# Low parts of the staged weight chunks on VectorE instead of GpSimd, with the staging steps spread out

**Trace summary.** How to read it: one execution, slowest core, us unless ns; L and a number is a source line. 1 busy time by engine, 2 the same in 40 slices (tenths; PEclk the granted TensorE clock), 3 DMA queues, 4 the chain that set the end, 5 groups by cost and what they waited for, 6 DMA issues and landing times.

```text
span 3101.3 us, 41616 instructions; the slowest of 8 cores (3071.9 to 3101.3 us)
## 1 busy us (share of the span) xinstructions
PE 2822.4 (91%) x15485; PEld 1518.5 (49%) x15485; DVE 1004.3 (32%) x1323; ACT 791.6 (26%) x1246; POOL 1045.1 (34%) x704
## 2 busy tenths in 40 slices
PE   5999967888888888389999999999999999799998
PEld 2444435666566654244445444444554545344443
DVE  4333325555544437212112121111211112122408
ACT  4343424444443443111111111111111111111110
POOL 2555546444333445512222222222222222123223
PEclk9999988999999999699999999999999999899999
DMA  7898986766667664471421521322312121333307
GB/s 250 279 292 287 289 272 196 231 229 216 214 213 215 197 186 149 150 277 62 143 69 55 202 91 62 122 83 69 142 63 68 55 68 55 109 106 112 136 28 258
DMA packets 168325, 488.26 MB, mean 157 GB/s; under 512 B 43456, under 2 KB 43584, under 8 KB 164672
## 3 DMA queue, kind: packets, MB, share of 16 engines
q1 hardware_dynamic: 98464, 299.40, 29.8%
q0 software_dynamic: 54720, 131.73, 13.0%
q10 hardware_dynamic: 14944, 54.47, 5.3%
HBM read 750.19 MB, written 175.64 MB: 299 GB/s over the span
## 4 chain that ended last, share of the span: by engine, by line
PE 64%; DMA 14%; issue 6%; DVE 5%; POOL 5%; ACT 3%; ACTq 1%; SPq 0%; DVEq 0%; POOLq 0%
DMA wr_scr<-XS 8%; PE pb L326 5%; PE pb L327 5%; PE pb L328 5%; PE pb L660 4%; PE pb L665 4%; PE pb L662 4%; PE pb L625 4%; PE pb L627 4%; PE pb L626 4%; PE pb L628 4%; PE pb L629 4%; PE pb L632 4%; POOL XS L1359 3%; PE pb L602 2%
## 5 line engine op out<-in xcount | busy, mean ns | idle before, releaser
L1359 POOL TENSOR_TENSOR XS<-XS 128x1024 bf16<-128x1024 f32 x192 | 419.6, 2195 | 528.0 <-ACT XS L1112 527.5
L326 PE MATMUL pb<-XW,R 128*128 128x256 bf16 (+1 forms) x1152 | 341.0, 296 | 93.7 <-ACT XW L1178 41.5
L1399 POOL DMA_INDIRECT R<-wr_scr,XC x158 | 156.9, 993 | 611.4 <-PE pb L632 598.1
L327 PE MATMUL pb<-XW,R 128*128 128x256 bf16 (+1 forms) x1152 | 341.0, 296 | 0.0
L328 PE MATMUL pb<-XW,R 128*128 128x256 bf16 (+1 forms) x1152 | 340.8, 296 | 0.0
L1022 DVE TENSOR_TENSOR XW<-pb,XW 128x512 f32<-128x512 f32 x79 | 54.7, 692 | 781.0 <-ACT XW L1327 781.0
L1112 ACT CAST XS<-XS 128x1024 bf16<-128x1024 f32 x192 | 199.0, 1044 | 290.6 <-DMA wr_scr<-XS 279.0
L625 PE MATMUL pb<-R,XW 128*128 128x512 bf16 x632 | 240.7, 381 | 10.6 <-DMA R<-wr_scr,XC 8.5
L660 PE MATMUL pb<-XS,XW 128*128 128x512 bf16 x632 | 240.2, 380 | 6.6 <-DMA XS<-wr_scr,XC 6.4
L1327 ACT ACTIVATE XW<-pb 128x512 f32<-128x512 f32 x79 | 47.2, 598 | 777.2 <-PE pb L629 777.2
L627 PE MATMUL pb<-R,XW 128*128 128x512 bf16 x632 | 241.0, 381 | 0.0
(11 more groups left out here) (183 smaller groups left out, 4691.0 us busy)
## 6 DMA issues: line engine op xcount, KB each, us to landing
XS<-w SPq DMA_DIRECT2D x192, 512.0 KB, 6.1
wr_scr<-XS SPq DMA_DIRECT2D x192, 512.0 KB, 7.6
y_scr<-XW SPq DMA_DIRECT2D x79, 512.0 KB
XS<-ws SPq DMA_DIRECT2D x24, 512.0 KB, 4.0
XW<-x ACTq DMA_DIRECT2D x16, 512.0 KB, 6.4
xT_scr<-XW ACTq DMA_DIRECT2D x16, 512.0 KB, 4.2
XW<-xT_scr ACTq DMA_DIRECT2D x8, 1024.0 KB, 11.6
R<-x ACTq DMA_DIRECT2D x16, 512.0 KB, 3.2
```

What stands on the lines that cost most here:

```text
L326: pe.matmul(out, sh, mh, start=first, stop=False)
L327: pe.matmul(out, sh, ml, start=False, stop=False)
L1359: gp.tensor_tensor(out=lo, in0=win[n % 3], in1=hi, op=ALU.subtract).then_inc(sem["gp_wlo"], 1)
```

**Old kernel.**

| what | value |
|---|---|
| time, median of 3 (lowest to highest) | 3108.32 us (3105.82 to 3112.27) |
| profiled execution: its own time | 3103.07 us |
| profiled execution: span of the slowest core (all cores) | 3101.3 us (3071.9 to 3101.3) |
| busy share: TensorE, VectorE, ScalarE, GpSimd | 91%, 32%, 26%, 34% |
| 100 to 400 us, by 100 us: TensorE busy; DMA share | 94.06, 94.11, 94.41 us; 0.90, 0.89, 0.92 |
| 600 to 1100 us, by 100 us: TensorE busy | 86.32, 87.79, 87.86, 82.77, 87.68 us |
| 600 to 1100 us, by 100 us: granted clock | 0.95, 0.95, 0.95, 0.93, 0.95 |
| 600 to 1100 us, by 100 us: VectorE busy | 51.84, 47.51, 50.78, 50.69, 51.99 us |
| TensorE waits for VectorE at L749, 100 to 450 us | 22.5 us in 10 waits |
| ScalarE waits at L1112 for stores to DRAM, 520 to 1120 us | 118.4 us in 58 waits |

**Computes.**

```python
q, k, v = x @ Wq + bq, x @ Wk + bk, x @ Wv + bv      # 1024 wide, 16 heads
q, k = elu(q) + 1, elu(k) + 1
attn = q @ (k^T v)                                   # by head
h = layernorm(x + (sigmoid(x @ Wg + bg) * attn) @ Wo + bo)
scores = softmax(h @ gate_w.T)                       # 2 of 4 groups, then 4 of 16 experts
y = sum over chosen e of c[e] * (silu(h @ w1[e]) * (h @ w3[e])) @ w2[e]
z = (silu(h @ ws1) * (h @ ws3)) @ ws2
out = layernorm(h + y + z)
```

**Patch.** VectorE makes the low parts of the first 238 chunks, GpSimd those of the last 18, which come beside the routing. The places in the programs of ScalarE and VectorE at which chunks are staged are new; their number for each tile and group stays. The waits of TensorE for a chunk's low part go to VectorE's semaphore.

```diff
-NVE = 16
-def gp_count(kind, c):
-    return AT[(kind, c)] - NVE + 1
+NVE = NSTAGE - PRE_H - 8
...
 # TensorE: the same for "wo", "ws1"
-                        pe.wait_ge(sem["gp_wlo"], gp_count(kind, c))
+                        pe.wait_ge(sem["ve_wlo"], AT[(kind, c)] + 1)
...
 # VectorE
-            def stage_lo(n):
-                hi, lo = stage_split(n)
-                ve.wait_ge(sem["se_whi"], n + 1)
-                ve.tensor_tensor(out=lo, in0=win[n % 3], in1=hi,
-                                 op=ALU.subtract).then_inc(sem["ve_wlo"], 1)
+            chunk = 0
+            def stage_lo(count=1):
+                nonlocal chunk
+                for n in range(chunk, chunk + count):
+                    hi, lo = stage_split(n)
+                    ve.wait_ge(sem["se_whi"], n + 1)
+                    ve.tensor_tensor(out=lo, in0=win[n % 3], in1=hi,
+                                     op=ALU.subtract).then_inc(sem["ve_wlo"], 1)
+                chunk += count
...
                 ve.tensor_scalar(out=t1b, in0=kf, scalar1=0.0, scalar2=None,
                                  op0=ALU.min).then_inc(sem["ve_kmin"], 1)
+                stage_lo(3 if t == 0 else 2)
...
                                         op1=ALU.add).then_inc(sem["ve_kk"], 1)
+                stage_lo(1)
...
                                  op=ALU.subtract).then_inc(sem["ve_kl"], 1)
+                stage_lo(4 if t == 0 else 2)
...
                                  op=ALU.subtract).then_inc(sem["ve_vl"], 1)
+                if t:
+                    stage_lo(PRE_A - 5)
...
                     if ec >= 2:
                         q_lo(n - 2)
+                    if cc == 0:
+                        stage_lo(2 if ec < 4 else 1)
+                    elif ec in ((1, 2, 4, 5, 7) if cc < NCH - 1 else (1, 3, 5, 7)):
+                        stage_lo(1)
...
                     if pr:
                         a_lo(n - 1)
+                    if cc in (0, NCH - 1) or pr % 2:
+                        stage_lo(1)
...
+                if cc:
+                    stage_lo(8 if cc == NCH - 1 else 2)
                 ln_sums(2 * cc)
                 ln_h(2 * cc)
+                if 0 < cc < NCH - 1:
+                    stage_lo(3)
                 ln_sums(2 * cc + 1)
...
 # ScalarE
             for t in range(NT):
-                if t == 0:
-                    stage_hi(3)
+                stage_hi(3 if t == 0 else 2)
...
-                stage_hi(4 if t == 0 else PRE_A - 1)
+                stage_hi(4 if t == 0 else 2)
                 se.wait_ge(sem["ve_vpre"], 2 * t + 2)
                 se.copy(out=vv[t % 2][:, 0:1024], in_=vf).then_inc(sem["se_vh"], 1)
+                if t:
+                    stage_hi(PRE_A - 5)
...
-                    elif cc < NCH - 1 or ec < 4:
+                    elif ec in ((1, 2, 4, 5, 7) if cc < NCH - 1 else (1, 3, 5, 7)):
                         stage_hi(1)
...
-                    if cc in (0, NCH - 1) or ec < 6:
+                    if cc in (0, NCH - 1) or ec % 2:
                         stage_hi(1)
...
-                if cc == NCH - 1:
-                    stage_hi(8)
+                if cc:
+                    stage_hi(8 if cc == NCH - 1 else 2)
                 ln_sd(2 * cc)
...
                 store_h(2 * cc)
+                if 0 < cc < NCH - 1:
+                    stage_hi(3)
...
 # GpSimd
-            stage_lo(8 + PRE_A * (NT - 1))
             gp.wait_ge(sem["ld_bob"], 16)
             for cc in range(NCH):
-                stage_lo((12, 8, 8, 8, 8, 8, 8, 4)[cc])
                 add_bias(2 * cc)
                 add_bias(2 * cc + 1)
-                stage_lo((8, 6, 6, 6, 6, 6, 6, 16)[cc])
```

More of the change, by code:

```diff
@@ L461, in tile_o @@
                     if m == 0:
-                        pe.wait_ge(sem["gp_wlo"], gp_count("wo", c))
+                        pe.wait_ge(sem["ve_wlo"], AT[("wo", c)] + 1)
                     at = slice(c * 256 + s * 128, c * 256 + s * 128 + 128)
@@ L516, in shared_h @@
                             if ic == 0:
-                                pe.wait_ge(sem["gp_wlo"], gp_count("ws1", 7))
+                                pe.wait_ge(sem["ve_wlo"], AT[("ws1", 7)] + 1)
                             pe.wait_ge(sem["ve_r"], 32 if ic else 30)
@@ L537, in shared_y @@
                 if g == 0:
-                    pe.wait_ge(sem["gp_wlo"], gp_count("ws2", 7))
+                    pe.wait_ge(sem["gp_wlo"], NSTAGE - NVE)
                     pe.wait_ge(sem["ve_tlo"], 2 * NST)
@@ L707, in tile_xlo @@
                                      op=ALU.subtract).then_inc(sem["ve_xlo"], 1)
-            for n in range(2):
-                stage_lo(n)
+            stage_lo(2)
             tile_xlo(0)
-            for n in range(2, NVE):
-                stage_lo(n)
+            stage_lo(14)
             ve.wait_ge(sem["ld_aux"], 16)
```

**After the run.** The edit saved 1.1% of the run time.

The changed kernel takes 3075.31 us (median of 4 runs, 3067.78 to 3079.91) against 3107.07 us for the kernel before (3098.09 to 3112.27): a ratio of 0.9888, 95% interval 0.9857 to 0.992, so 31.8 us less. In the comparisons further down, medians may count executions in which a die ran at a lower clock; the ratios leave those out.

The account below looks back on a forecast made before the run. Until the routing TensorE sets the end, waiting for small ScalarE and VectorE steps slowed by GpSimd. Savings of 40 us of waits, 15 us at v's split and 15 us of clock: 3108 - 70 = 3038 us, range 2985 to 3092.

Parts of the forecast that it names:

- the spread: Projection groups: staging slots go from 14 bunched steps a group to the whole group, where ScalarE had waited 118.4 us for stores.
- from long steps on VectorE to TensorE's waits: Projection groups: GpSimd's 2.2 us subtractions stretch VectorE's small steps (0.41 to 2.35 us), and TensorE waits for slowed steps.
- 83 us of waits: Projection groups: TensorE waits 34.7 + 27.3 + 20.8 us for small ScalarE and VectorE steps; half, 40 us, was to go.
- VectorE's load and latency: Projection groups: low parts add 150 us, unstretched steps give back about 146 us; load stays near half, latency falls.
- the strongest way to a slower kernel: In-order VectorE passes late-store waits to TensorE; half of 118 us with nothing won gives about 3165 us; slower 0.10.
- The clock term: Projection groups: granted clock of 0.95 rises with fewer waits; half of the 5% of 600 us, 15 us, is gained.
- For k and v 15 us: At 100 to 450 us, 15 us of TensorE's 22.5 us wait for VectorE's last split of v goes; DMA caps the rest.
- Experts and tail: The experts and the tail of the kernel: forecast to stay as they are.

**Why the forecast had the side right and the size wrong.**

**The outcome and its cause.** The change gained 31.8 us, and the half of it that the forecast mentioned in one sentence, the spread, made the gain. With ScalarE's staging steps put at the new places alone, low parts left on GpSimd, the kernel took 0.9795 of the time before (about 3051 us, against 3075 us for the whole change); with the move to VectorE alone, at the old places, it took 1.0133 of it (3152 us). In the kernel before, TensorE waited 62.0 us in the groups (520 to 1120 us) for ScalarE's relu and gate steps, which free its banks; in that time ScalarE stood 18.5 us at staging casts for stores and ran such casts for 16.5 us. With the spread alone these waits came to 9.0 us, with no staging cast in them, and groups 1 to 7 fell from 594.5 to 548.5 us. The move puts 17.4 us of that back: 565.9 us. How long ScalarE waits for stores does not by itself give the time: it did so for 118.4 us in the kernel before (3107 us), 38.5 us with the move alone (3152 us), 20.2 us with the spread alone (3051 us) and 40.5 us in the fastest kernel of the study (3026 us). It counts where TensorE's next bank stands behind the wait.

**The step that failed: from long steps on VectorE to TensorE's waits.** The prediction saw VectorE instructions of 0.41 us take up to 2.35 us beside GpSimd and put the 83 us of waits down to them. The first half is right: the sum step went from 1348 to 535 ns. The second is right for a small part only: the stretched steps account for an estimated 11.5 us, in the wait for attention's last low part (20.8 us, less 1.16 us in each of 8 groups, which it takes where nothing is stretched). The other 62.0 us were waits for ScalarE, and in none of that time did ScalarE wait for VectorE; how far stretched steps had made it late earlier on is not shown. Two runs bear it out. With the move alone the small steps are short and the kernel is slower; with the spread alone and the gate's slots moved off its end, the sum step still takes 756 ns, and the kernel is the fastest of all (0.9706 of the time before, about 3026 us). So the side came out right through a part of the change to which the sum gave no term of its own, and that the time fell inside the range is in part luck.

**VectorE's load and latency.** The forecast was that VectorE stays about half busy and that its steps come earlier. Its load was forecast well: it was busy 336 us of the 600 us from 520 to 1120 us, 307 us before. But it works in order, and its low parts waited for ScalarE's casts, 88.2 us in 58 waits in that window, with the reading of the next bank behind them. The prediction had named this as the strongest way to a slower kernel, at 3165 us; the move alone measured 3152 us. With the low parts made one step later, the same work behind the reading of the bank, groups 1 to 7 fell from 565.9 to 541.6 us, below the 548.5 us of the spread alone, and the kernel to 0.9781: what the move costs is its place in VectorE's order.

**The terms of the sum.** Of 83 us of waits 40 us were to go; about half of that went: 14.8 us on the slowest cores (82.8 to 68.0 us in 520 to 1120 us), 20.3 us in groups 1 to 7 as the median of all cores. The clock term, 15 us, was about right: the granted clock went from 0.94 to 0.97, and TensorE's busy time for the same matmuls fell by 11.9 us. For k and v 15 us were forecast, by shorter waits for the split of v. That split itself fell from 2385 to 1226 ns, but TensorE's wait for it, 100 to 450 us, only from 21.6 to 18.7 us (median of the cores), and the stage ended 3.9 us earlier. ScalarE's waits for stores in that window were 177.7 us (149.3 us before) and DMA busy 0.95 (0.89 before). That stores bound this stage is what the waits suggest; no run took stores away from it. Nor is the size of this term settled by one execution: two other kernels with the same programs in this stage ended it at 441.5 and 436.5 us, against 447.2 us here and 451.1 us before. Group 0 took 4.0 us more, which was not foreseen; every run with new places or the move shows it (96.3 us and over, 93.7 us before), and its cause is open.

**What stayed.** Experts and tail were forecast unchanged, and are.

**What to carry to other kernels.**

When an engine that works in order frees the banks of the busy engine, ask of each instruction put into its stream what it waits for, and put it behind the step that frees the bank; its duration counts where the busy engine's next work hangs on it. When a profile shows two signs at once, long instructions and a wait for stores, look up which of them ends the wait in the timeline before giving the whole wait to either. A change that moves work and spreads it should be tried in its two halves: here the spread alone gained 64 us by its ratio and the move alone lost 41 us (0.0205 and 0.0133 of 3107 us).

**What the runs showed of the hardware.**

VectorE instructions with two inputs in SBUF were stretched beside GpSimd subtractions: two that take 0.42 us each undisturbed took 4.50 us together in the worst place seen (attention's last low parts, with the spread alone), while instructions with an input in PSUM kept 480 and 418 ns. One input in SBUF was no protection: k's minimum step (128x1024, input and output in SBUF) took 694 ns each time in the kernel before and up to 2597 ns with the spread alone. Work on GpSimd whose result nothing uses cost 63.4 us in groups 1 to 7 of the changed kernel. In the fastest kernel the sum step of q still took 756 ns, and TensorE's waits for the relu step of q came to 0.7 us there.
